# Where a piece of row spectra stands among the three taps of a convolution row

### What is the reference?

```python
def _L0_conv_ref(x, W):
    xf = jnp.fft.rfft2(x, axes=(1, 2))
    low = xf[:, :modes, :modes, :]
    out_low = jnp.einsum('bxyc,xycd->bxyd', low, W.astype(xf.dtype))
    out_f = jnp.pad(out_low, ...)
    return jnp.fft.irfft2(out_f, s=(h, w), axes=(1, 2))

def _L1_conv_ref(inputs, w, b):
    def step(carry, row):
        x = row + carry
        r = jax.nn.relu(conv_row(x) + b)     # 5 taps along the width
        return (r, r)
    _, out_rows = lax.scan(step, jnp.zeros_like(rows[0]), rows)

x = x + _L0_conv_ref(_gn(x), L0_conv_W)
x = x + _L1_conv_ref(_gn(x), L1_conv_w, L1_conv_b)
```

### What was edited?

The 16 matmul calls of a piece (32 instructions) move by one group: behind the first group of the second tap, in place of behind both groups of the first tap. The wait ahead of them moves with them. No instruction is added or left out.

```diff
                         if m == 2:
                             last.then_inc(conv_done, 1)
-                    if m == 0 and piece_at(t) is not None:
-                        wait(pe, out_done, 2 * (t - 1))
-                        row_idft(*piece_at(t), (6, 7))
+                        if m == 1 and g == 0 and piece_at(t) is not None:
+                            wait(pe, out_done, 2 * (t - 1))
+                            row_idft(*piece_at(t), (6, 7))
```

### What does the profiler show before the change?

One profiled execution on the slowest core, in us unless ns is written; L12 is line 12 of the kernel. 1 busy time (PEld: TensorE's weight loads), 2 busy tenths in 40 slices (PEclk: granted clock), 3 DMA queues, 4 the chain that ended last, 5 costly groups with the idle time before them and its releaser, 6 DMA issues.

```text
span 3423.8 us, 96433 instructions
## 1 busy us (share of the span) xinstructions
PE 3232.1 (94%) x39702; PEld 1640.4 (48%) x39702; DVE 2483.3 (73%) x4701; ACT 2007.2 (59%) x3988; POOL 54.9 (2%) x100
## 2 busy tenths in 40 slices
PE   6999999954799999999999999999999999999998
PEld 2333333333555555555555555555555455555554
DVE  4666566613487877787877878778888788888887
ACT  5666666612466665666656666656666566666665
POOL 1000000000000000000000000000000000000000
PEclk9999999966899999999999999999999999999999
DMA  9999999848788889888798888888888988888886
GB/s 404 420 409 406 409 408 405 351 61 200 228 229 227 229 229 263 234 231 228 223 260 239 230 231 228 251 239 231 233 228 240 255 231 237 232 235 228 240 235 180
DMA packets 1201341, 896.88 MB, mean 262 GB/s; under 512 B 73744, under 2 KB 1157136, under 8 KB 1168016
## 3 DMA queue, kind: packets, MB, share of 16 engines
q1 hardware_dynamic: 1195152, 885.40, 84.5%
q0 software_dynamic: 3504, 4.81, 0.5%
q10 hardware_dynamic: 2256, 0.52, 0.1%
HBM read 584.43 MB, written 306.18 MB: 260 GB/s over the span
## 4 chain that ended last, share of the span: by engine, by line
PE 86%; DMA 10%; issue 2%; DVE 1%; SPq 1%; ACT 0%; ACTq 0%; DVEq 0%
PE ps L592 41%; PE ps L551 14%; PE ps L618 9%; PE ps L420 9%; DMA arena<-in_x_dram 8%; PE ps L571 7%; PE ps L443 2%; PE ps L507 2%; DMA row_spectra<-arena 1%; PE ps L431 1%; PE ps L493 1%; SPq L293 1%; DMA arena<-modes_out 0%; DMA modes_out<-arena 0%; DVE arena L779 0%
## 5 line engine op out<-in xcount | busy, mean ns | idle before, releaser
L592 PE MATMUL ps<-arena,conv_w 64*64 64x512 f32 x12288 | 1455.8, 600 | 6.7 <-issue 6.7
L694 ACT ACTIVATE arena<-ps,bias 128x512 f32<-128x512 f32 x1024 | 703.2, 687 | 941.0 <-PE ps L592 878.3
L914 DVE SCALAR_TENSOR_TENSOR arena<-ps,neg_bias,arena 128x512 f32<-128x512 f32 x1022 | 767.0, 751 | 477.8 <-PE ps L592 431.2
L592 PEld LDWEIGHTS ps<-arena,conv_w 64*64 64x64 f32 x12288 | 432.8, 133 | 722.3 <-issue 719.2
L926 DVE TENSOR_TENSOR arena<-ps,arena 128x512 f32<-128x512 f32 x1024 | 654.0, 680 | 4.1 <-PE ps L618 4.1
L551 PE MATMUL ps<-arena,tables 64*128 64x256 f32 x4096 | 558.1, 393 | 18.5 <-DVE arena L904 17.3
L654 ACT ACTIVATE arena<-arena 128x512 f32<-128x512 f32 x640 | 408.5, 644 | 249.1 <-DMA arena<-in_x_dram 249.1
L420 PE MATMUL ps<-arena,tables 128*64 128x512 f32 x2048 | 485.4, 613 | 54.7 <-DMA arena<-in_x_dram 54.7
L618 PEld LDWEIGHTS ps<-tables,arena 64*128 64x128 f32 x8192 | 333.9, 138 | 418.1 <-issue 418.1
L711 ACT ACTIVATE arena<-ps,norm 128x256 f32<-128x256 f32 x1024 | 492.4, 567 | 2.1 <-PE ps L571 2.1
L618 PE MATMUL ps<-tables,arena 64*128 64x64 f32 x8192 | 447.5, 229 | 1.9 <-DVE arena L926 1.5
(11 more groups left out here) (68 smaller groups left out, 846.9 us busy)
## 6 DMA issues: line engine op xcount, KB each, us to landing
arena<-in_x_dram SPq DMA_DIRECT2D x256, 1024.0 KB, 15.8
arena<-in_x_dram SPq DMA_DIRECT2D x512, 512.0 KB, 6.5
out_dram<-arena SPq DMA_DIRECT2D x256, 512.0 KB, 6.3
out_dram<-arena SPq DMA_DIRECT2D x512, 256.0 KB, 4.0
row_spectra<-arena SPq DMA_DIRECT2D x16, 2048.0 KB, 14.7
arena<-row_spectra SPq DMA_DIRECT2D x64, 512.0 KB, 3.9
arena<-modes_out SPq DMA_DIRECT2D x40, 128.0 KB, 11.4
arena<-in_L_conv_W_dram SPq DMA_DIRECT2D x128, 32.0 KB, 2.0
```

The costliest lines, as they stand in the source:

```text
L592: last = nc.tensor.matmul(ps[4 + g][to:to + 64, :], conv[rows, m, :], moving(g, m)[rows], start=(m == 0), stop=(m == 2))
L694: nc.scalar.activation(r[g][t % 2], ps[4 + g][:, :], ACT.Relu, bias=bias[:, 0:1]).then_inc(r_done, 1)
L914: nc.vector.scalar_tensor_tensor(u[g][:, :, :, 1:P + 1], ps[4 + g][:, :].rearrange("p (a q j) -> p a q j", a=2, q=2), neg_bias[:, 0:1], gx ...
```

### How long did it take before?

| what | value |
|---|---|
| time, median of three runs | 3422.07 us (3421.18 to 3422.11) |
| the profiled execution: its own time, its span | 3425.62 us, 3423.8 us |
| TensorE matmuls busy | 3232.1 us (94%) |
| VectorE, ScalarE busy | 2483.3 us (73%), 2007.2 us (59%) |
| chain that ended last: TensorE's share | 86%, of which the convolution (L592) 41% |
| convolution matmuls (L592), 12288 | 1455.8 us busy |
| row spectra matmuls (L507), 2048, half of them in the loop | 82.1 us busy |

### What was expected?

The prediction took TensorE to bound the loop over rows; 4.4 us gained by the loads' head start against 3.2 us of stall gave -1.2 us, about 3421 us, between 3416 and 3427.

### Did it help?

The edit cost 0.61% of the run time.

The changed kernel takes 3443.86 us (median of 6 runs, 3441.86 to 3446.05) against 3422.09 us for the kernel before, timed beside it: a ratio of 1.0061, with a 95% interval of 1.005 to 1.0071. It is slower by 21.8 us. The profiled execution has a span of 3442.6 us (3423.8 us before).

The account below looks back on a forecast made before the run.

Parts of the forecast that it names:

- TensorE bounds the loop, so only its own gains and losses in the 32 rows count: Loop over rows: work follows without a gap, so only TensorE's losses or gains in the 32 rows move the end.
- The wait ahead of the piece only takes the head start of its loads: four loads, 0.14 us: Ahead of the piece: one group later, four loads slip under the convolution, saving 0.14 us a piece, 4.4 us in all.
- Six groups of 0.457 us, one after another, so that a group's place more means 0.457 us later: A row's convolution: its six groups take 2.74 us, 0.457 us each, so the piece moves from 1648.41 to 1648.87.
- A stall of 0.1 us at the transposes, since the copies come 0.46 us later: Transposes behind ScalarE's copies: slack falls from 0.51 to 0.05 us; a stall of 0.1 us a piece, 3.2 us.
- The way to the slower side: TensorE blocked at the moved wait, about 3431.5 us: At the moved wait: TensorE restarts late, losing 0.3 us in each of 32 pieces; slower by over 0.2% had chance 0.12.
- the 0.05 us that the prediction read between VectorE's end and the piece's first load: Semaphore time ahead of the piece, from VectorE's end (1648.34) to the first load (1648.39), about the slack left at the transposes.

### Why was the prediction wrong?

The prediction put the changed kernel at 3421 us, as fast as before. It is slower, 3443.86 us against 3422.09 us, because a piece between the two groups of one tap takes away the partner with which a group shares the array. The convolution of a row has three taps, each for two groups of images, and a piece is a block of 32 other matmuls that stands in 32 of the 512 rows. The groups work in pairs: group 0 on the two quarters of TensorE's array whose input and output rows lie in the same half, group 1 on the other two. A pair takes 0.91 us (a third of the convolution's 2.74 us in a row without a piece) and a group alone 0.85 us. In a row with a piece the work from the first tap to the transposes grew from 3.83 us to 4.46 us; 32 such rows make 20.2 us.

The Trainium skill says under Tiling Modes of "TensorEngine Tiling (Array Packing)" that different tiles of the array can load weights and multiply in parallel. The trace agrees, with 0.91 us for both groups of a tap against 0.85 us for one alone.

Point by point:

- **TensorE bounds the loop, so only its own gains and losses in the 32 rows count.** This held. From the first piece to the last the loss is 19.1 us, and the spans differ by 18.8 us.
- **The wait ahead of the piece only takes the head start of its loads: four loads, 0.14 us.** The mechanism held, the size was smaller: with the piece behind the whole second tap, where no pair is parted, four loads ran ahead and the piece took 0.98 us in place of 1.08 us, 0.10 us less. In the change this gain is lost in the greater loss.
- **Six groups of 0.457 us, one after another, so that a group's place more means 0.457 us later.** This is the step that failed. The 2.74 us of a row's convolution divided by six is the duration of no group: a row holds three pairs of 0.91 us, and a group alone took 0.85 us. A place inside a pair costs an extra 0.85 us of a group alone, less what of the piece runs beside it, and nothing in the sum had a term for it. With all taps of one group ahead of the other's, the same 24 matmuls took 3.65 us in place of 2.74 us. With the piece between the groups of the first tap, at the moment at which it starts in the kernel before (0.90 us into the row), the kernel took 3447.61 us.
- **A stall of 0.1 us at the transposes, since the copies come 0.46 us later.** No stall came. The copies came 0.76 us later in the row (they end 4.08 us after the start of its first tap, where it was 3.32 us), but the parted tap moved the transposes back by 0.63 us too: the copies end 0.38 us ahead of them. Put behind the whole second tap, the piece did bring a stall, 0.56 us a row.
- **The way to the slower side: TensorE blocked at the moved wait, about 3431.5 us.** The side was right; the cause was not, and the loss was more than twice as large. With the wait put back to its old place and the matmuls left between the groups, the kernel took 3444.53 us, as slow as the change.

That the order on the quarters matters, and not the place as such, is shown by the same piece at the same place with its calls sorted so that the first half runs on the quarters that group 0 leaves free: a row took 4.23 us in place of 4.46 us, and the kernel 3435.14 us. It doesn't take back the whole loss: of the 0.40 us that stay, some 0.1 us is by my estimate a wait of the transposes for ScalarE's copies, and in the rest the second group still starts late, 0.89 us after the first group's last turn began. Which order would bring them together was not tried.

### What carries over to other kernels?

Before something is put between two matmuls, see whether they share the array: the signs here were equal loads that come in fours, and 24 matmuls of 0.6 us each that take 2.74 us together. A block of other work belongs between such sets, not inside one; here even a block whose calls were sorted to begin on the quarters left free gave back only 0.23 of the 0.63 us. Dividing a stretch by the number of its calls gives a rate, not the duration of one, and what a call costs when its partners are taken away has to be asked by itself.

### What did the runs show of the hardware that was not expected?

- Matmuls on different quarters start out of program order. In the changed kernel four of the piece's matmuls start from 1656.47 on, ahead of two convolution matmuls (1656.88) of the second tap's first group, whose calls stand before the piece's in the program. The Trainium skill states in Part 3 of "TensorE: Matmul & The Clock Gate" that matmuls start and end in strict program order; this row differs from it, for matmuls on quarters of the array.
- A wait of the transposes for ScalarE costs more than the 0.05 us that the prediction read between VectorE's end and the piece's first load: with the piece behind the second tap the copies end at 1054.44 + 1.09 = 1055.53, the transposes' loads start at 1055.75, 0.22 us later, and their matmuls at 1055.79.
